# One dummy matmul ahead of the wait for a group's row maxima in the second attention layer

**Trace summary.** The page is one execution under the profiler, slowest core; times in us unless marked ns, Lnnn a source line. Parts: engine busy times, 40 slices in busy tenths (PEclk is TensorE's granted clock), DMA queues, the critical chain, the costliest instruction groups (busy, mean ns, idle before and its releaser), DMA issues.

```text
span 1520.2 us, 27048 instructions
## 1 busy us (share of the span) xinstructions
PE 1410.9 (93%) x9167; PEld 592.0 (39%) x9167; DVE 1199.0 (79%) x2130; ACT 1068.1 (70%) x1936; POOL 676.9 (45%) x744
## 2 busy tenths in 40 slices
PE   8998999999999999899999999999999999999966
PEld 3333333335554333454542323223232325452565
DVE  7777888778777777778788899998989998777543
ACT  3665666576666766788788788887878868886622
POOL 5422434134423754686755551614413137761233
PEclk8999999999999998899999999999999989997989
DMA  3696685855762243565311552211112056541252
GB/s 96 180 274 204 196 262 170 271 156 157 222 206 76 78 145 109 170 197 162 107 30 53 151 172 60 64 43 43 43 49 57 22 153 197 155 124 49 84 185 84
DMA packets 125231, 199.81 MB, mean 131 GB/s; under 512 B 16729, under 2 KB 91187, under 8 KB 125095
## 3 DMA queue, kind: packets, MB, share of 16 engines
q1 hardware_dynamic: 115910, 184.23, 41.0%
q0 software_dynamic: 6016, 12.71, 2.4%
q10 hardware_dynamic: 3168, 1.15, 0.3%
HBM read 123.90 MB, written 72.59 MB: 129 GB/s over the span
## 4 chain that ended last, share of the span: by engine, by line
PE 68%; ACT 10%; DVE 8%; DMA 5%; issue 4%; SPq 2%; ACTq 1%; POOL 1%; another core or an unknown queue 0%; POOLq 0%; DVEq 0%
PE ps L1281 19%; PE ps L1248 12%; PE ps L1269 12%; ACT P L1471 7%; DVE Mb L1597 6%; PE ps L1362 6%; PE ps L1377 5%; PE ps L1214 4%; PE ps L1289 2%; DMA STK<-Mt 2%; PE ps L1315 1%; PE ps L1254 1%; PE ps L1230 1%; PE ps L1334 1%; ACT OR L1478 1%
## 5 line engine op out<-in xcount | busy, mean ns | idle before, releaser
L1597 DVE TENSOR_REDUCE Mb<-ps 128x1 f32<-128x512 f32 (+1 forms) x1090 | 930.4, 901 | 172.0 <-PE ps L1248 166.1
L1471 ACT ACTIVATE P<-ps 128x512 f32<-128x512 f32 (+1 forms) x1251 | 795.6, 705 | 216.8 <-PE ps L1269 151.7
L1269 PE MATMUL ps<-STK 32*128 32x512 f16 (+1 forms) x1536 | 400.6, 391 | 27.0 <-DMA STK<-Mt 7.9
L1281 PE MATMUL ps<-P,V 128*32 128x512 f32 x3072 | 422.2, 624 | 0.9 <-ACT P L1471 0.3
L1248 PE MATMUL ps<-STK 32*128 32x512 f16 (+1 forms) x1536 | 392.3, 394 | 23.9 <-DVE Mb L1597 9.7
L1248 PEld LDWEIGHTS ps<-STK 32*128 32x128 f16 (+1 forms) x1536 | 101.6, 94 | 333.8 <-ACT P L1471 100.9
L1269 PEld LDWEIGHTS ps<-STK 32*128 32x128 f16 (+1 forms) x1536 | 106.6, 94 | 215.1 <-ACT P L1471 75.1
L1281 PEld LDWEIGHTS ps<-P,V 128*32 128x32 f32 x3072 | 62.0, 109 | 120.1 <-issue 114.2
L1362 PE MATMUL ps<-XT,WE 128*128 128x128 f32 x696 | 98.6, 288 | 9.8 <-issue 5.9
L1871 POOL DMA_INDIRECT xs<-ROW,slot x64 | 63.3, 989 | 85.4 <-DVE slot L1688 70.3
L1362 PEld LDWEIGHTS ps<-XT,WE 128*128 128x128 f32 x696 | 87.4, 197 | 31.5 <-issue 13.8
(11 more groups left out here) (160 smaller groups left out, 1413.6 us busy)
## 6 DMA issues: line engine op xcount, KB each, us to landing
WE<-wx SPq DMA_DIRECT2D x87, 576.0 KB
STK<-qka SPq DMA_DIRECT2D x56, 480.0 KB, 6.6
qka<-HL SPq DMA_DIRECT2D x84, 256.0 KB
STK<-qkb SPq DMA_DIRECT2D x64, 256.0 KB, 2.7
qkb<-HL SPq DMA_DIRECT2D x96, 128.0 KB
X<-xs SPq DMA_DIRECT2D x77, 129.5 KB
xs<-pad SPq DMA_DIRECT2D x8, 1036.0 KB, 7.2
qka<-HL SPq DMA_DIRECT2D x42, 128.0 KB
```

The costliest lines, as they stand in the source:

```text
L1269: mm = eng.matmul(ps[:, bank + i, :], l_, r_, start=True, stop=True)
L1281: mm = eng.matmul(ps[32 * j:32 * j + 32, OB, :], V[:, b % 3, kt, at:at + 32], P[:, st % 3, j, :], start=(kt == 0 and (b >= B or hh % 2 == ...
L1471: eng.activation(P[:, st % 3, j:j + n, :], ps[:, bank:bank + n, :], ACT.Exp, scale=SCALE_A if g < 4 * B else SCALE_B).then_inc(sem("exp"), 1)
L1597: eng.tensor_reduce(Mb[:, g % 2, at:at + 4 * n - 3:4], ps[:, bank:bank + n, :], AX, ALU.max).then_inc(sem("mx"), 1)
```

**Starting point.**

- time, median of 3: 1511.84 us (1510.56 to 1514.94)
- profiled execution: 1522.1 us, span 1520.2 us
- TensorE (PE) busy: 1410.9 us, 93%
- VectorE (DVE) busy: 1199.0 us, 79%
- ScalarE (ACT) busy: 1068.1 us, 70%
- GpSimd (POOL) busy: 676.9 us, 45%
- granted clock of TensorE, mean: 0.963 of full speed
- chain that ended last, by engine: PE 68%, ACT 10%, DVE 8%, DMA 5%, issue 4%

**Computes.**

```python
# attention B, per batch: N = 512 rows, H = 16 heads, hd = 8
qkv = jnp.einsum('bnc,dc->bnd', x, W_qkv).reshape(B, N, 6, H, hd).transpose(2, 0, 3, 1, 4)
q = jnp.concatenate((qkv[0], qkv[1]), axis=-1)
k = jnp.concatenate((qkv[2], qkv[3]), axis=-1)
v = jnp.concatenate((qkv[4], qkv[5]), axis=-1)
q = q * cos + rotate_half(q) * sin
k = k * cos + rotate_half(k) * sin
attn1 = einsum('bhid,bhjd->bhij', q1, k1) * scale
attn2 = einsum('bhid,bhjd->bhij', q2, k2) * scale
probs = softmax(attn1) - lam * softmax(attn2)
out = einsum('bhij,bhjd->bhid', probs, v)
```

**Change tried.** In `mrow`, for the groups of the second attention layer, one matmul is issued after the wait for the bank and ahead of the wait for the group's maxima. It multiplies a 128x128 bf16 tile of ones by the same tile read four times (512 columns), and writes all 512 columns of the bank. The transposition then writes its 16x128 part of the bank over that. Nothing reads the dummy's result, and the waits, the order of the stages and the banks are as before.

```diff
             def mrow(g):
                 bank = bank_for("mrow", g)
+                if g >= 4 * B:
+                    eng.matmul(ps[:, bank, :], ones[:, :], ones[:, :].rearrange("p (o n) -> p o n", o=1).broadcast_to([128, 4, 128]),
+                               start=True, stop=True)
                 on.wait_ge("mx", reduced_all[g])
                 eng.transpose(ps[0:16, bank, 0:128], Mb[:, g % 2, :], idf[:, :]).then_inc(sem("mt"), 1)
```

**Outcome.** About level: a run takes 0.43% more time than it did.

With the change the kernel takes 1521.72 us (median of 27 executions, 1513.02 to 1537.76), against 1513.01 us for the kernel before in the same comparison. The ratio is 1.0043, 95% interval 1.0025 to 1.0061: slower by about 6.5 us by the ratio, while the two medians lie 8.7 us apart. Three of the 27 executions, the slowest (1535.8 to 1537.8 us), were in a slower state of the chip, at granted clocks of 0.959 to 0.963, and the ratio leaves them out.

The account below looks back on a forecast made before the run. The prediction took TensorE, fullest engine and holder of 68% of the chain, to bound the kernel. It summed 1511.8 + 7.5 (dummies' cost) - 2 (clock) to about 1517 us, range 1506 to 1526 us.

Parts of the forecast that it names:

- What bounds the kernel there: Where the change acts, TensorE is fullest, busy 734 of 785 us, and holds 68% of the chain that ended last.
- The price of one dummy: In TensorE's stream, one 512-column matmul costs about 0.22 us, from four in 0.87 us; 64 cost 14 us at full clock.
- The idle time to be filled: TensorE's idle time just before the transpositions: 3.2 us over 55, about 4 us for 64, leaving some 10 us pushed back.
- Idle time elsewhere: Idle time elsewhere in the layer takes up part of some 10 us, leaving 7 to 8 us on the end.
- The clock: TensorE's clock averages 0.97 over 785 us, a deficit of about 24 us; dummies fill few of the gaps, returning 2 us.
- The sum: Whole kernel: 1511.8 us plus 7.5 us of cost minus 2 us from the clock, about 1517 us.
- The way to faster: Dummies, one per 12 us, keep TensorE's clock up: 18 us back against 8 us cost, about 1502 us; faster has chance 0.2.

**Why the prediction was right, and which terms were off.**

The main cause: 64 dummy matmuls take 0.23 us each in TensorE's in-order stream, 14.7 us in all, at places where the engine had no idle time to give (its idle time in the layer was 58.8 us before and 59.4 us after). Of this, 6.5 us reached the end. A somewhat higher granted clock went with it and returned a part, by estimate 3.6 us; the rest of the difference is not explained. The kernel went from 1513.0 to 1521.7 us (ratio 1.0043, interval 1.0025 to 1.0061). That the columns cost, and not mainly the instruction or its place, is shown by these runs. With the same dummy cut to 8 columns the kernel was within noise of before (ratio 0.9983, 0.9955 to 1.0011). With three dummies ahead of the wait, 48.6 us of added stream, it took 37 us more. With the same three behind the transposition, which then is held back by nothing, it still took 31 us more. With one behind, which took 0.34 us of the stream, it was 0.42% slower than before, where the change in the same comparison was 0.28% slower.

- **What bounds the kernel there.** The prediction took TensorE as the fullest engine and the chain's main holder. This was right: of 48.6 us added by three dummies per group, 45.5 us came out at the end at equal clock (an estimate that takes the effect of the clock out, told below), and of the change's 14.7 us, 8.5 us.
- **The price of one dummy.** Predicted 0.22 us from four products in 0.87 us, measured 0.23 us from its start to the transposition's. The size was right, but the four products were no measure of it: they have 32 rows each and partly run over one another (in the same timeline, at 1012.84 us, three of them stand in 0.39 us together), so that the agreement is in part luck. By the Trainium skill, "TensorE: Matmul & The Clock Gate", section "Wait — 56ns, not 53.3ns?", products of 512 columns, issued back to back, start 215.7 ns apart at the higher clock; the trace agrees, with a little more at the change to another kind of product.
- **The idle time to be filled.** Predicted about 4 us ahead of the transpositions. The size was right. The step that failed is that the dummies would fill it: most of it is spent in the wait for the bank, ahead of the dummy, and not in the wait for the maxima that the dummy precedes. After the change 2.3 us of it stand ahead of the dummies and 0.3 us behind them. Before, it was 3.2 us. So less than 1 us was filled.
- **Idle time elsewhere.** Predicted to take up part of the rest, by the 68% of the chain. It took up none in the profiles: from the first to the last transposition of the layer PE idled 58.8 us before, and 59.4 and 59.7 us in two profiles of the change. The one exception is the run with three dummies behind each transposition, with 54.9 us. A likely reading, which no run isolates: TensorE waits there for ScalarE and VectorE, which themselves wait for TensorE, so that work put into its stream moves these waits along and does not shrink them. That about half of the work reached the end all the same is therefore not shown to come from idle time, and the closeness of 7.5 us to the cost at equal clock is in part luck.
- **The clock.** Predicted to return 2 us. In the comparison with the clock of every execution, the mean rose from 0.9651 to 0.9683, and the loss to the clock, span times (1 - clock), fell from 53.0 to 48.3 us (4.7 us, 2 standard errors 2.7). Among executions of one and the same kernel, one us more of this loss goes with 0.76 us more of span; by that, 3.6 us were returned. The gross cost at equal clock is then 4.9 + 3.6 = 8.5 us, where the prediction had 7.5 us. Whether it is the dummies' columns that raise the clock is not shown: with the dummy of 8 columns the loss fell by 5.0 us (2 standard errors: 5.0).
- **The sum.** 7.5 - 2 = 5.5 us was predicted, and 6.5 us (first comparison) and 4.3 us (second, 0.28% of 1521 us) were measured. The sum held although the way to it was partly wrong: a cost 1 us too low and a return 1.6 us too low nearly cancelled.
- **The way to faster** asked for 18 us back from the clock. Only 3.6 us came. The gaps that the prediction blamed stand ahead of score products, where no dummy goes, and stayed: one of 1.11 us is in both traces, and the layer has 15 gaps of over 0.8 us in each. But such gaps are not the whole cause of the falls, as the last section shows.

Left open: 14.7 us of stream came out as 8.5 us by the executions (2 standard errors: about 2 us), while the idle time shows nothing taken up. In the two profiles of the layer, TensorE's busy time grew by 5.4 us only. The lower clock held for 10 us less (61 against 72 us), which at half speed gives back about 5 us, and some 4 us remain that no row places. And a product on half the output columns behind the transposition cut the clock loss by 12.4 us, more than the change's own, for a reason that no run here isolates.

**What to carry to other kernels.**

Filler work in the stream of an in-order engine that is nearly full costs time, here between half and nearly all of its own length, unless the wait that it precedes is one that really ends last there: look where the idle time stands, ahead of the wait before it or between it and the instruction it covers, before counting it as free. Do not count on idle time elsewhere to absorb added work: in this kernel, with the engine 93% busy, next to none of it was taken up. Where the clock varies between executions, compare the granted clock along with the time, or a cost and a return that partly cancel look like a small cost.

**What the runs showed of the hardware.**

- The granted clock falls in a stream that is 93% busy. In the layer of the kernel before it fell 9 times. Two of the falls, those at 1059 and 1387 us, came about 2 us after gaps of 0.93 and 1.11 us; but no gap of over 0.8 us stands in the 12 us ahead of the one at 994 us, and 9 of the 15 gaps of over 0.8 us have no fall within 5 us behind them. So what makes the clock fall stays open. In the profiled executions TensorE stood at the lower level for 72 us of the 858 us of the layer before, for 61 and 51 us in two profiles of the change, for 48 us with the dummy of 8 columns and with three dummies ahead, and for 20 us with three dummies behind each transposition. These are single executions. The mean over the whole kernel differs between executions of the same program, 0.961 to 0.971 over 23 of the kernel before, and the span with it.
- One us of clock loss went with 0.76 us of time, not 1 us, though the engine is the fullest (0.64 to 0.86 by the set of executions). A likely reason, not tested, is that for part of the slow stretches it was not what the end waited for.
- A product of 512 columns over the whole array took 0.23 us of the stream, and one on 64 output columns, before products of 32 rows, 0.34 us; three such in a row took 0.77 us. At the lower clock a dummy over the whole array took 0.40 us (at 1379.40 us of the kernel after). One of 8 columns, over the whole array, took 0.02 us in one place and 0.04 us in the mean.
